# A fused selective scan and expert attention: iterations written out, softplus a step earlier, three of four row tiles of a read-out on ScalarE and GpSimd

## The diff under test

All iterations are written out, with constants in every wait. The last part of softplus (an exponential and a logarithm on ScalarE) moves from step 11 to step 10, and VectorE's use of it (`dt_next`) from step 12 to 11, with the banks' order changed to match. For states 0 to 14 VectorE reads out row tile 0 alone; ScalarE scales tiles 2, 3 and then 1, the last once VectorE has read tile 0 of the same bank, and GpSimd adds three tiles in one instruction. TensorE's transposes into either bank wait for ScalarE.

```diff
-                 10: [("dtp.0", "prepare", 12), ("dtp.1", "prepare", 12), ("c", "prepare", n)]}.get(n, [])
+                 10: [("dtp.0", "prepare", 11), ("dtp.1", "prepare", 11), ("c", "prepare", n)]}.get(n, [])
...
-        y = sb("y", [P, 2, D])
+        y = sb("y", [P, D])
...
-        ytmp = sb("ytmp", [P, 2, 2, D])
-        yside = sb("yside", [P, 2, D])
+        ytmp = sb("ytmp", [P, 2, T - 1, D])
+        yside = sb("yside", [P, T - 1, D])
...
         def iterations(eng, one):
-            for i in range(-1, 4):
-                one(i)
-            with eng.Fori(4, NB - 1) as i:
-                one(i)
-            for i in range(NB - 1, NB + 3):
+            for i in range(-1, NB + 3):
                 one(i)
...
-                g.tensor_tensor(yside[:], y_next[:, 2:4, :] if n == 0 else yside[:], ytmp[:, n % 2],
+                g.tensor_tensor(yside[:], y_next[:, 1:4, :] if n == 0 else yside[:], ytmp[:, n % 2],
                                 ALU.add).then_inc(added_c, 1)
...
-                for t in (2, 3):
-                    ins = a.activation(ytmp[:, n % 2, t - 2, :], hT[1][:, (t - 2) * D:(t - 1) * D], ACT.Copy,
+                for t in (2, 3, 1):
+                    if t == 1:
+                        act.wait_ge(read_out, read_by_vector(i, n, 0))
+                    ins = a.activation(ytmp[:, n % 2, t - 1, :], hT[t // 2][:, t % 2 * D:(t % 2 + 1) * D], ACT.Copy,
                                        scale=(c_next if n < 2 else ccur)[:, t, n:n + 1])
                 ins.then_inc(scaled_c, 1)
...
                             empty(i, "c", c_next[:],
                                   shared("c")[:].rearrange("p (t k) -> p t k", t=T)[:, :, RANK + NS:LOW])
-                        if n == 11:
                             act.wait_ge(act_prep, step(ACT_PREP, "abs", b))
                             a.activation(sp[:], sp[:], ACT.Exp, scale=-1.0).then_inc(act_prep, 1)
...
-                if n == NS - 1 and k == 1:
+                if n == NS - 1:
                     dve.wait_ge(added_c, (i + 1) * SCALES)
-                src = yside if k == 1 else y_next if n == 0 else y
-                dst = x2a if n == NS - 1 else y
-                for t in (2 * k, 2 * k + 1):
-                    start = src[:, t - 2 * k, :]
-                    ins = w.scalar_tensor_tensor(out=dst[:, t, :], in0=hT[k][:, (t % 2) * D:(t % 2 + 1) * D],
+                for t in (2 * k, 2 * k + 1) if n == NS - 1 else (0,):
+                    start = yside[:, t - 1, :] if t > 0 else y_next[:, 0, :] if n == 0 else y[:]
+                    ins = w.scalar_tensor_tensor(out=x2a[:, t, :] if n == NS - 1 else y[:], in0=hT[k][:, (t % 2) * D:(t % 2 + 1) * D],
...
-                    if "prepare" in on and n == 12:
+                    if "prepare" in on and n == 11:
                         b = i + 1
                         dve.wait_ge(act_prep, step(ACT_PREP, "softplus", b))
...
-                    if k == 1 and (n - 1) % NS in OFF:
+                    if (n - 1) % NS in OFF:
                         wait(pe, scaled_c, scaled(i, n - 1))
-                    else:
+                    if k == 0 or (n - 1) % NS not in OFF:
                         wait(pe, read_out, read_by_vector(i, n - 1, k))
```

## The computation

```python
xp = jnp.einsum('bld,kd->blk', x, W_x)                  # 64 low-rank columns, then B and C (16 each)
dt = softplus(jnp.einsum('blr,dr->bld', dt_lowrank, W_dt) + b_dt)
def step(h, inp):
    A_bar = jnp.exp(dt_t[:, :, None] * A)
    h = A_bar * h + dt_t[:, :, None] * B_t[:, None, :] * x_t[:, :, None]
    y_t = jnp.einsum('bdn,bn->bd', h, C_t)              # the read-out: sum over states of h * C
...
x = x + (ys + norm(x) * D_param)
rw = gating(norm(x), sim, gates)                        # 16 weights a position
q, k, v = sum over experts e of rw[e] * (norm(x) @ {q,k,v}_proj[e])
attn = softmax(causal(q @ k.T / 8)) @ v
x = x + sum over e of (attn * rw[e]) @ o_proj[e]
```

## Where the time went without the edit

| | |
|---|---|
| median of three runs | 1669.42 us |
| profiled execution: time / span | 1674.72 / 1672.5 us |
| busy: VectorE (DVE) | 1384.5 us, 83% |
| busy: TensorE (PE) | 1370.9 us, 82% |
| busy: GpSimd (POOL) | 1139.3 us, 68% |
| busy: ScalarE (ACT) | 870.2 us, 52% |
| mean granted TensorE clock | 0.921 |
| chain that ended last | PE 37%, DVE 37%, issue 17%, ACT 5% |

### Profiler output for the unedited kernel

How to read it: one execution, slowest core, us unless ns; L and a number is a source line. 1 busy time by engine, 2 the same in 40 slices (tenths; PEclk the granted TensorE clock), 3 DMA queues, 4 the chain that set the end, 5 groups by cost and what they waited for, 6 DMA issues and landing times.

```text
span 1672.5 us, 35104 instructions
## 1 busy us (share of the span) xinstructions
PE 1370.9 (82%) x11380; PEld 1194.2 (71%) x11380; DVE 1384.5 (83%) x3111; ACT 870.2 (52%) x1774; POOL 1139.3 (68%) x638
## 2 busy tenths in 40 slices
PE   2447678888889788888989888898988889898997
PEld 1336668777787778677777777777787777877885
DVE  3998988989889888888988988798898889889530
ACT  2656364655646375564646555363655646463211
POOL 3998577778778676777777777776777777675011
PEclk8557889999999999999999999899999999999997
DMA  4140303021311213031131303113130311210101
GB/s 167 69 178 30 137 1 140 27 115 40 140 40 63 115 38 125 15 139 39 54 124 38 134 7 139 39 62 116 38 128 13 139 39 68 97 39 2 39 1 38
DMA packets 40751, 124.20 MB, mean 74 GB/s; under 512 B 6145, under 2 KB 23746, under 8 KB 32194
## 3 DMA queue, kind: packets, MB, share of 16 engines
q1 hardware_dynamic: 40642, 123.03, 19.3%
HBM read 80.03 MB, written 8.91 MB: 53 GB/s over the span
## 4 chain that ended last, share of the span: by engine, by line
PE 37%; DVE 37%; issue 17%; ACT 5%; DVEq 2%; DMA 1%; POOL 1%; ACTq 0%; SPq 0%; POOLq 0%
PE mb L1118 15%; DVE h L877 14%; PE mb L1150 11%; DVE acc L923 7%; DVE y L903 6%; PE hT L1106 4%; PE mb L1222 2%; PE mb L1139 2%; ACT ytmp L602 1%; DVE x2a L903 1%; DVE st L829 1%; DVE st L833 1%; PE mb L1127 1%; ACT mixT L617 1%; DVE mx L1024 1%
## 5 line engine op out<-in xcount | busy, mean ns | idle before, releaser
L877 DVE TENSOR_TENSOR_SCAN h<-abar,v 128x512 f32<-128x512 f32 x512 | 620.1, 1215 | 35.3 <-issue 21.8
L591 ACT ACTIVATE abar<-dt,negA 128x512 f32<-128x512 f32 x480 | 332.1, 692 | 521.6 <-DVE h L877 521.6
L1118 PE MATMUL mb<-whi,xhi 128*128 128x192 f16 x2048 | 511.7, 250 | 80.3 <-DVE dt_next L1052 44.4
L486 POOL TENSOR_TENSOR v<-u,bb 128x1024 f32<-128x1024 f32 x224 | 529.7, 2368 | 8.3 <-DVE h L877 6.4
L1118 PE MATMUL mb<-whi,xlo 128*128 128x192 f16 x2048 | 511.3, 250 | 0.0
L1118 PE MATMUL mb<-wlo,xhi 128*128 128x192 f16 x2048 | 511.2, 250 | 0.0
L498 POOL TENSOR_TENSOR yside<-yside,ytmp 128x512 f32<-128x512 f32 x224 | 289.5, 1292 | 281.8 <-ACT ytmp L602 281.6
L1106 PE MATMUL hT<-ident,h 128*128 128x128 f32 x2048 | 305.4, 297 | 156.5 <-DVE h L877 154.8
L923 DVE SCALAR_TENSOR_TENSOR acc<-mb,rws,acc 128x192 f32<-128x192 f32 x896 | 316.9, 413 | 113.3 <-PE mb L1118 110.9
L1106 PEld LDWEIGHTS hT<-ident,h 128*128 128x128 f32 x2048 | 253.8, 154 | 194.3 <-DVE h L877 106.3
L1118 PEld LDWEIGHTS mb<-whi,xhi 128*128 128x128 f16 x2048 | 203.9, 100 | 94.6 <-DVE dt_next L1052 47.7
(11 more groups left out here) (134 smaller groups left out, 1390.0 us busy)
## 6 DMA issues: line engine op xcount, KB each, us to landing
bb<-b_rows SPq DMA_DIRECT2D x64, 1024.0 KB, 5.8
xt<-x_dram SPq DMA_DIRECT2D x16, 512.0 KB, 4.8
dt<-dt_next SPq DMA_DIRECT2D x16, 512.0 KB, 2.9
u<-u_next SPq DMA_DIRECT2D x16, 512.0 KB, 3.9
late<-x2a SPq DMA_DIRECT2D x16, 512.0 KB, 2.9
late<-late SPq DMA_DIRECT2D x16, 512.0 KB, 3.7
out_dram<-outt SPq DMA_DIRECT2D x16, 512.0 KB, 3.0
late<-Wqkv_dram SPq DMA_DIRECT2D x1, 3072.0 KB, 11.1
```

Of the source, the lines that this page charges most:

```text
L486: g.tensor_tensor(v[:, n % 4], src[:], bb[:, n, :].unsqueeze(1).broadcast_to([P, CH, L]), ALU.mult).then_inc(v_done, 1)
L591: a.activation(abar[half][:], src[:, half, :], ACT.Exp, scale=negA[:, half, n:n + 1]).then_inc(abar_done, 1)
L877: w.tensor_tensor_scan(h[:, n % 2, half, :], abar[half][:], v[:, n % 4, half, :], 0.0, ALU.mult, ALU.add).then_inc(scan_done, 1)
L1118: ins = m.matmul(dst, s[:, c, t * P:(t + 1) * P], wt[:, c, e * QKV:(e + 1) * QKV], start=j == 0, stop=j == len(parts) - 1)
```

## Expected

No single engine bounds the steady iterations; VectorE and TensorE alternate in the lead. Read-out 61 + loop 24 + softplus 15 - 20 given back = 80 us, so 1669 - 80 = 1589 us, range 1540 to 1645.

## Measured

Change in run time: -3.2%.

The changed kernel takes 1616.2 us (median of 4 runs, 1615.71 to 1617.23) beside 1669.72 us for the kernel before on the same chip: a ratio of 0.9683, with a 95% interval from 0.9666 to 0.9700, so 53.5 us less. The forecast was 1589 us, 80 us less.

A forecast was written before the change was run, and what follows sets the result against it.

The forecast's parts named there:

- the shorter read-out: VectorE's state read-out: 0.38 us less in 15 of 16 steps, ten led by VectorE; 3.8 us an iteration, 61 us over 16.
- the softplus: Softplus a step sooner frees two banks sooner; 15 us taken of the 44.4 us that TensorE stood for that.
- the loop: Writing it out removes VectorE's 2.15 us of idle time ahead of an iteration's first scan; 11 passes make 24 us.
- hand the lead to each other: Steady iterations: VectorE runs back to back in gating and first expert steps, waits 0.25 us for TensorE in two-expert steps.
- it has room: ScalarE, busy 53.7 of 95.8 us, gets 0.46 us more per step, 7 us an iteration, and can take it.
- The give-back: 20 us returned for ScalarE's added work, GpSimd's longer addition (8.1 us an iteration) and TensorE's transposes waiting for ScalarE.
- The slow end: Last three steps: GpSimd falls two steps behind, ScalarE, TensorE and VectorE wait in turn; some 7 us an iteration, near 1700 us.

## Afterwards

### Why the prediction was right in its direction and range, and too large by a half

The forecast was 1589 us, between 1540 and 1645, and 1616.2 was measured: 53.5 us of the forecast 80. Two terms of the sum failed, the shorter read-out by 17 us and the softplus by 15; the loop, by luck, gave 6 us more than forecast. The main cause of the outcome is in two parts of similar size. Written out alone, the iterations make the kernel 30 us faster (1643.1 beside 1673.4 us). The rest of the change with the loop kept makes it 24 us faster (1649.7 us), and nearly all of that is the shorter read-out: between two kernels without a loop that differ in it alone, it gives 24.4 us.

In what follows a step is the time between VectorE's first scans of two of the 16 states, and times of steps and iterations are means over the twelve iterations in which all stages run.

**Which engine leads.** The forecast said that VectorE and TensorE hand the lead to each other within an iteration. That is right as far as it goes: with 6.6 us of TensorE's matmuls left out of each iteration, the kernel with the long read-out and no loop is 35 us faster (1643.1 to 1607.6), so TensorE leads in part of it. But the forecast left out a third engine. In steps 2, 7 and 11 VectorE waits for TensorE, and TensorE for ScalarE.

**The loop: 24 us forecast, 30 measured.** The forecast multiplied VectorE's idle time where one pass of the loop ends and the next begins, 2.15 us with nothing to wait for, by 11 passes. The mechanism was right: the idle time, 21.5 us over ten boundaries in the kernel before, is gone when the iterations are written out, and with the loop put back into the changed kernel it totals 24.3 us over ten. What the other 9 us are was not tried. In the traces steps 0 to 2, right behind the boundary, together take 18.5 us an iteration when written out and 19.1 in the kernel before, where TensorE spends 6.5 us of them at the 1.2 GHz level of its clock instead of 3.7.

On this the Trainium skill, "Runtime: NRT & Kernel Launch", section "Instruction fetch mechanics", says that instructions are prefetched in sequence and that a taken branch out of the pages held forces a fetch of its target before execution goes on. The traces agree as far as they go: the straight code shows no idle time at the boundaries, and in the kernel before an instruction transfer of 8 KB (queue q14) starts within 0.25 us of the start of each of the ten idle stretches. It takes 0.3 to 0.6 us where VectorE stands for 2.0 to 2.3, so the traces do not show that the fetch is all of the wait.

**The shorter read-out: 61 us forecast, less 20 given back; 24.4 measured. This is the larger of the two steps that failed.** The forecast took 0.38 us in ten steps led by VectorE as won, 3.8 us an iteration. The times here are those of the two kernels without a loop that differ in the read-out alone. Two things were off. First, eight steps gave that much, 3.05 us an iteration with 0.25 more in smaller pieces. Second, 1.3 us of it is lost again in the same iteration, so that the net is 2.0 us (94.1 to 92.1).

Most of that loss, 0.9 us, is ScalarE, of which the forecast said that it has room. It has, over the iteration: it is busy 58.1 of 92.1 us. But the third row tile that it now scales stands in its queue ahead of operations that TensorE waits for. In steps 7 and 11 ScalarE's read-out takes 1.19 us instead of 0.82, what is queued behind it begins 0.36 us later, TensorE, idle until then, starts 0.36 us later, and each step is 0.37 us longer, in every one of the twelve iterations (6.23 to 6.60 and 7.99 to 8.35). In step 2 it is 0.2 us. The traces show this without exception; no run moved the third tile to test it. The remaining 0.3 us are in step 12, where TensorE's granted clock is at its 1.2 GHz level for 3.4 us in ten of twelve iterations instead of six; at the full clock the step keeps its gain (6.60 to 6.21).

That it was TensorE's queue that took the gain back is not shown. With 6.6 us of its matmuls left out, read-out and softplus are worth 57 us instead of 27, but of the difference of 2.8 us an iteration 2.5 lie in step 2, where nothing was left out and the clock differs: with all products it is at 1.2 GHz for part of that step in 1 of 12 iterations with the long read-out and in 11 with the short one, with fewer products in 12 and in 2.

**The give-back: 20 us forecast for GpSimd, ScalarE and the new waits together.** As an estimate from the traces it was some 23 us: ScalarE's 0.9 us over 15 iterations, and 8.9 in the first scan. GpSimd's addition grew by 0.54 us (1.29 to 1.83), as worked out. In the steady iterations that costs nothing: with a third of the addition left out they take 92.1 us instead of 92.2, and GpSimd is busy 78.7 of 92.1 us. It costs where the pipeline fills: in the first scan TensorE and VectorE have little other work, the chain of waits runs over GpSimd's queue, and the first `rws` (the scaled gate that VectorE forms once an iteration) comes 8.9 us later than before; the smaller addition brings 7.1 of that back. So the size was near, and the places were not foreseen. The slow end that the forecast named, GpSimd falling behind in the last three steps of an iteration, did not come.

The new wait of TensorE's transposes for ScalarE shows at step 1. Here are VectorE's first scan of that step and TensorE's transposes behind it, in four fences: VectorE and TensorE without the loop but with the long read-out, then both in the changed kernel (start, us, operation, idle before).

```profile
865.02 1.22 DVE L873 TENSOR_TENSOR_SCAN h<-abar,v 128x512 f32<-128x512 f32 x1
```

```profile
868.19 1.09 PE L1102 MATMUL hT<-ident,h 128*128 128x128 f32 x8 [0.88 <-DVE h L873]
```

```profile
857.42 1.22 DVE L875 TENSOR_TENSOR_SCAN h<-abar,v 128x512 f32<-128x512 f32 x1
```

```profile
860.59 1.54 PE L1102 MATMUL hT<-ident,h 128*128 128x128 f32 x8 [2.55 <-ACT ytmp L601]
```

The transposes start 3.17 us behind the scan in both. VectorE has its second scan done 0.4 us sooner, but now ScalarE's third tile ends last. ScalarE's next copy (`mixT`), for which TensorE's output product in step 2 waits, comes only 0.2 us sooner as well. That is the 0.2 us of step 2: with the clock at 2.4 GHz throughout, it takes 5.31 us with the long read-out and 5.51 with the short one. No run isolated this wait.

**Softplus: 15 us forecast, nothing that can be told measured.** This is the other step that failed. With its last part and VectorE's use of it put back a step later the ratio to the kernel before is 0.9674 (0.9636 to 0.9711) beside 0.9683 for the whole change. The forecast took part of TensorE's 44.4 us of waiting for `dt_next` as won. TensorE still waits 2.2 us for it in each iteration, now ahead of a transpose. Steps 11 and 12 do become shorter, 15.7 us together with the later place and 14.8 with the earlier, but step 2 becomes longer by the same 0.9 (5.70 to 6.58). There it is TensorE's clock: the step has a stretch at 1.2 GHz in 3 of 12 iterations with the later place and in 11 with the earlier, and takes 5.51 us in both kernels where it has none. Why the clock falls there stays open.

The sum again, with what was measured: 30 for the loop, 24 for the read-out net of the first scan, none to be told for the softplus: 54 us against 53.5.

### What to carry to other kernels

An engine with room over an iteration is not free at every step. Before moving work onto it, look at what stands behind the new piece in its queue and who waits for that: here 0.37 us of added work lengthened two steps by 0.37 us each, on an engine that is idle for over a third of the time. Count a gain over a whole iteration, step by step, and subtract what is lost again, before multiplying. An engine that has room in the steady state may also be the limit where the pipeline fills, so price its added work there too. And when an engine is relieved as a test, compare the steps that were not touched: here they held most of the difference.

### What the runs showed of the hardware that had not been expected

GpSimd's added work slowed neither VectorE nor itself: VectorE's scan took 1215 ns before and after, and GpSimd's products of 1024 columns 2368 and 2375 ns, with GpSimd's busy share up from 68% to 79%. The Trainium skill, "Perfetto Trace Analysis", section "Optimizing Scalar/DVE Operations", warns that offloading between these two might not help since they share a read port of the on-chip memory; these traces, in which VectorE's large operations take one operand from PSUM, show no such loss.

Passing a loop's boundary left VectorE idle for 2.0 to 2.5 us each time, ten times in each of two kernels, in a loop whose body is some 96 us long.

TensorE's clock moved between its two levels at other steps when other engines' work changed. In the changed kernel step 2 took 5.51 us in the one of twelve iterations that had the 2.4 GHz level throughout and 6.68 in the eleven that had 3.4 us at 1.2 GHz.
